# Expert weights by register and by a fourth place, and the closing projections in two parts: one change in a two-block network kernel

## What was changed

In the first experts the weights get four places (`WR`) where outputs and hidden rows keep three; a copy now waits for the addition two tiles back rather than for the one just before it. In the second experts W2 is no longer copied: TensorE reads the expert's offset into a register of its own and takes W2 where it lies; a place of W1 comes free at `h_ready` and no longer at `y_ready`. At the end a closing projection of the second half has two parts, over the first seven head pairs (`project_pairs`) and over the last pair (`project_last`); the scores of the last chunk alternate between the two heads. The diff, cut:

```diff
+    WR, LEAD = 4, 2
...
-        wt = sb("weights", [P, R, STRIDE0])
+        wt = sb("weights", [P, WR, STRIDE0])
...
-                    mm = nc.tensor.matmul(bank[:, H_BANK + u, i * P:(i + 1) * P], wt[:, u, i * P:(i + 1) * P],
...
+                    mm = nc.tensor.matmul(bank[:, Y_BANK + u, 0:D], hT[:, u, i * P:(i + 1) * P], wt[:, j % WR, W2_AT + i * D:W2_AT + (i + 1) * D],
...
             def fetch(j, at):
-                nc.vector.tensor_copy(wt[:, j % R, :], WB[:, bass.ds(at, STRIDE0)]).then_inc(w_ready, 1)
-
-            for j in range(R - 1):
+                nc.vector.tensor_copy(wt[:, j % WR, :], WB[:, bass.ds(at, STRIDE0)]).then_inc(w_ready, 1)
+
+            for j in range(LEAD):
                 fetch(j, weights_of(j))
-            ahead = weights_of(R - 1)
+            ahead = weights_of(LEAD)
             for j in range(SLOT_TILES0):
-                if j + R - 1 < SLOT_TILES0:
-                    if j:
-                        dve.wait_ge(y_out, j)
-                    fetch(j + R - 1, ahead)
-                if j + R < SLOT_TILES0:
-                    ahead = weights_of(j + R)
+                if j + LEAD < SLOT_TILES0:
+                    if j + LEAD >= WR:
+                        dve.wait_ge(y_out, j + LEAD - WR + 1)
+                    fetch(j + LEAD, ahead)
+                if j + LEAD + 1 < SLOT_TILES0:
+                    ahead = weights_of(j + LEAD + 1)
                 dve.wait_ge(y_ready, j + 1)
                 dve.wait_ge(x_turned, j // TPC + 1)
-                nc.vector.tensor_tensor(slots[:, j, :], bank[:, Y_BANK + j % R, 0:D], wt[:, j % R, B2_AT:B2_AT + D], ALU.add).then_inc(y_out, 1)
+                nc.vector.tensor_tensor(slots[:, j, :], bank[:, Y_BANK + j % R, 0:D], wt[:, j % WR, B2_AT:B2_AT + D], ALU.add).then_inc(y_out, 1)
...
                     nc.scalar.activation(hT[:, u, i * P:(i + 1) * P], bank[:, H_BANK + u, i * P:(i + 1) * P], ACT.Relu,
-                                         bias=wt[:, u, B1_AT + i:B1_AT + i + 1]).then_inc(h_out, 1)
+                                         bias=wt[:, j % WR, B1_AT + i:B1_AT + i + 1]).then_inc(h_out, 1)
...
-        w2 = sb("w2", [P, R, HB * D])
...
-            def made(j):
+            def weights_of(j):
+                return pe.value_load(r.weight_at[0:1, j:j + 1], min_val=0, max_val=(EXPERTS - 1) * r.hidden)
+
+            def made(j, at):
                 u = j % R
                 pe.wait_ge(h_out, j + 1)
-                pe.wait_ge(w2_ready, j + 1)
                 if j >= R:
                     pe.wait_ge(y_out, j - R + 1)
                 for i in range(HB):
-                    mm = nc.tensor.matmul(bank[:, Y_BANK + u, 0:D], hT[:, u, i * P:(i + 1) * P], w2[:, u, i * D:(i + 1) * D],
+                    mm = nc.tensor.matmul(bank[:, Y_BANK + u, 0:D], hT[:, u, i * P:(i + 1) * P], W2[:, bass.ds(at + i * D, D)],
                                           start=(i == 0), stop=(i == HB - 1))
                 mm.then_inc(y_ready, 1)
 
+            pe.wait_ge(k.experts_in, 32)
             turn(0)
             turn(1)
             hidden(0)
             for j in range(SLOT_TILES):
+                at = weights_of(j)
                 if j % TPC == 1 and j // TPC + 2 < NT:
                     turn(j // TPC + 2)
                 if j + 1 < SLOT_TILES:
                     hidden(j + 1)
-                made(j)
+                made(j, at)
...
         def _(dve):
             dve.wait_ge(k.experts_in, 32)
+            def weights_of(j):
+                return dve.value_load(r.weight_at[0:1, j:j + 1], min_val=0, max_val=(EXPERTS - 1) * r.hidden)
+
+            ahead = weights_of(0)
             for j in range(SLOT_TILES):
-                u = j % R
-                at = dve.value_load(r.weight_at[0:1, j:j + 1], min_val=0, max_val=(EXPERTS - 1) * r.hidden)
                 if j >= R:
-                    dve.wait_ge(y_ready, j - R + 1)
-                nc.vector.tensor_copy(w1[:, u, :], W1[:, bass.ds(at, r.hidden)]).then_inc(w1_ready, 1)
-                nc.vector.tensor_copy(w2[:, u, :], W2[:, bass.ds(at, HB * D)]).then_inc(w2_ready, 1)
+                    dve.wait_ge(h_ready, j - R + 1)
+                nc.vector.tensor_copy(w1[:, j % R, :], W1[:, bass.ds(ahead, r.hidden)]).then_inc(w1_ready, 1)
+                if j + 1 < SLOT_TILES:
+                    ahead = weights_of(j + 1)
...
         head_of = lambda s: s // 2 % 2
-        keys_of = lambda s: s // G * 2 + s % 2
...
-                rows = head_rows(head_of(s))
-                at = keys_of(s) * P
+                h, kt = tile_of(n, s)
+                rows = head_rows(h)
+                at = kt * P
...
+                coupled = n == NCHUNKS - 1
+                pe.wait_ge(p_ready, n * S + G * g + (2 + 2 * half if coupled else 3 + half))
                 kt = 2 * g + half
                 for j in range(4):
                     q, h = divmod(j, 2)
-                    s = G * g + 2 * h + half
+                    s = G * g + (2 * half + h if coupled else 2 * h + half)
                     mm = nc.tensor.matmul(bank[32 * j:32 * j + 32, O_BANK, 0:HALF], values[pair % 2][:, kt, h, :],
                                           probs[:, s % PR, q * HALF:(q + 1) * HALF], start=(kt == 0), stop=(kt == NK - 1),
                                           tile_position=(0, 32 * j), skip_group_check=True)
...
             def project(i):
-                c = i - QC
                 pe.wait_ge(k.attn_scaled, i + 1)
-                if c < 0:
-                    pe.wait_ge(m_out, NCHUNKS * UNITS)
-                else:
-                    pe.wait_ge(gated, QC)
-                    pe.wait_ge(last_scaled, c + 1)
+                pe.wait_ge(m_out, NCHUNKS * UNITS)
                 for t in range(TPC):
                     at = i * CHUNK + t * P
-                    to = bank[:, project_bank(i), t * P:(t + 1) * P]
-                    if c < 0:
-                        mm = nc.tensor.matmul(to, attnT[:, at:at + P], w.woT[:, :], start=True, stop=True)
-                    else:
-                        nc.tensor.matmul(to, attnT[0:ROWS, at:at + P], w.woT[0:ROWS, :], start=True, stop=False)
-                        mm = nc.tensor.matmul(to, last_rows[:, c, t % 2 * P:(t % 2 + 1) * P], w.wo_last[:, t // 2, :],
-                                              start=False, stop=True)
+                    mm = nc.tensor.matmul(bank[:, project_bank(i), t * P:(t + 1) * P], attnT[:, at:at + P], w.woT[:, :], start=True, stop=True)
+                mm.then_inc(projected, 1)
+
+            def project_pairs(c):
+                pe.wait_ge(k.attn_scaled, QC + c + 1)
+                pe.wait_ge(gated, QC)
+                if c:
+                    pe.wait_ge(last_scaled, c)
+                for t in range(TPC):
+                    at = (QC + c) * CHUNK + t * P
+                    nc.tensor.matmul(bank[:, project_bank(QC + c), t * P:(t + 1) * P], attnT[0:ROWS, at:at + P], w.woT[0:ROWS, :],
+                                     start=(t == 0), stop=False, skip_group_check=True)
+
+            def project_last(c):
+                pe.wait_ge(last_scaled, c + 1)
+                for t in range(TPC):
+                    mm = nc.tensor.matmul(bank[:, project_bank(QC + c), t * P:(t + 1) * P], last_rows[:, c, t % 2 * P:(t % 2 + 1) * P],
+                                          w.wo_last[:, t // 2, :], start=False, stop=True, skip_group_check=True)
                 mm.then_inc(projected, 1)
...
             ending = {(NCHUNKS - 2, 18 + 4 * i): (project, i) for i in range(QC)}
             ending.update({(NCHUNKS - 1, 6 + 2 * c): (spread_sums, c) for c in range(QC - 1)})
-            ending.update({(NCHUNKS - 1, 16 + 5 * c): (project, QC + c) for c in range(QC - 1)})
+            ending.update({(NCHUNKS - 1, 15 + 4 * c): (project_pairs, c) for c in range(QC)})
+            ending.update({(NCHUNKS - 1, 17 + 4 * c): (project_last, c) for c in range(QC - 1)})
...
             for half in range(2):
                 weigh(n, S // G - 1, half)
             spread_sums(QC - 1)
-            project(2 * QC - 1)
+            project_last(QC - 1)
```

More of the change, by code:

```diff
@@ L619, in hidden @@
                 for i in range(HB):
-                    mm = nc.tensor.matmul(bank[:, H_BANK + u, i * P:(i + 1) * P], wt[:, u, i * P:(i + 1) * P],
+                    mm = nc.tensor.matmul(bank[:, H_BANK + u, i * P:(i + 1) * P], wt[:, j % WR, i * P:(i + 1) * P],
                                           slotsT[:, j // TPC % TR, j % TPC * P:(j % TPC + 1) * P], start=True, stop=True)
@@ L629, in made @@
                 for i in range(HB):
-                    mm = nc.tensor.matmul(bank[:, Y_BANK + u, 0:D], hT[:, u, i * P:(i + 1) * P], wt[:, u, W2_AT + i * D:W2_AT + (i + 1) * D],
+                    mm = nc.tensor.matmul(bank[:, Y_BANK + u, 0:D], hT[:, u, i * P:(i + 1) * P], wt[:, j % WR, W2_AT + i * D:W2_AT + (i + 1) * D],
                                           start=(i == 0), stop=(i == HB - 1))
@@ L1204, in sorted_experts @@
```

(10 more changed lines are left out.)

## What the kernel has to compute

```python
# block 0: top-2 of 8 experts, hidden 256
for e in range(8):
    h = relu(xs @ W1[e] + b1[e]); ye = h @ W2[e] + b2[e]
    y = y + (e_sorted == e)[:, None] * ye
# block 1: top-1 of 8 experts, hidden 512, no biases
for e in range(8):
    h = relu(x @ W1[e]); y = h @ W2[e]
    out = out + gate[..., e:e + 1] * y
# block 1: softmax attention, 16 heads of width 8, 2048 keys
attn = softmax(einsum('bqhd,bkhd->bhqk', q, k))
out = einsum('bhqk,bkhd->bqhd', attn, v).reshape(b, s, 128)
s = out @ wo.T
x = x + s * silu(experts(xn))
```

## The kernel as it stood

| what | us |
|---|---|
| median of 3 runs (lowest to highest) | 1801.45 (1799.94 to 1804.24) |
| the profiled execution's own time | 1806.11 |
| its span | 1804.4 |
| busy: TensorE matmul / weight load | 1603.7 / 628.7 |
| busy: VectorE / ScalarE / GpSimd | 1532.8 / 1344.7 / 419.1 |
| first experts, 158.5 to 250.5: TensorE / VectorE / ScalarE busy | 85.49 / 56.17 / 53.62 of 92.00 |
| second experts, 480 to 569: TensorE / VectorE / ScalarE busy | 80.58 / 43.27 / 40.37 of 89.00 |

### Its profile

The page is one execution under the profiler, slowest core; times in us unless marked ns, Lnnn a source line. Parts: engine busy times, 40 slices in busy tenths (PEclk is TensorE's granted clock), DMA queues, the critical chain, the costliest instruction groups (busy, mean ns, idle before and its releaser), DMA issues.

```text
span 1804.4 us, 39731 instructions
## 1 busy us (share of the span) xinstructions
PE 1603.7 (89%) x15479; PEld 628.7 (35%) x15479; DVE 1532.8 (85%) x1816; ACT 1344.7 (75%) x2636; POOL 419.1 (23%) x805
## 2 busy tenths in 40 slices
PE   6794989365598999999999999999999999999998
PEld 5453853254495222222222222222222222222224
DVE  4762637758845999999999999999999999999983
ACT  3112647315442698999999999999999999999995
POOL 3372027426300002223132021420111202101020
PEclk9896989757797799999999999999999999999999
DMA  7214121303031001011011010110101101101111
GB/s 247 62 53 129 56 60 52 116 10 86 15 56 39 4 6 29 15 30 31 13 30 24 12 24 6 25 22 8 23 9 21 25 5 25 18 12 24 30 30 42
DMA packets 89579, 68.66 MB, mean 38 GB/s; under 512 B 32176, under 2 KB 78032, under 8 KB 89392
## 3 DMA queue, kind: packets, MB, share of 16 engines
q1 hardware_dynamic: 77872, 48.00, 10.7%
q0 software_dynamic: 11520, 18.12, 4.8%
HBM read 25.20 MB, written 23.18 MB: 27 GB/s over the span
## 4 chain that ended last, share of the span: by engine, by line
DVE 56%; PE 6%; issue 4%; DMA 2%; SPq 1%; POOL 0%; ACT 0%; POOLq 0%; DVEq 0%
DVE at_tops L1730 55%; PE bank L1602 2%; PE bank L1618 2%; DMA at_shiftT<-at_shift 1%; DMA queries<-at_shiftT 1%; DVE at_neg L1723 1%; PE bank L1590 0%; SPq L1441 0%; PE bank L1638 0%; PE bank L1636 0%; PE bank L1639 0%; SPq L1350 0%; DVE inverses L1336 0%; PE bank L1647 0%; SPq L1454 0%
## 5 line engine op out<-in xcount | busy, mean ns | idle before, releaser
L1730 DVE TENSOR_REDUCE at_tops<-bank 128x1 f32<-128x1024 f32 x1024 | 1171.4, 1215 | 15.9 <-PE bank L1590 15.1
L1692 ACT ACTIVATE experts_then_probs<-bank 128x512 f32<-128x512 f32 x2048 | 1104.9, 599 | 102.9 <-PE bank L1602 83.0
L1590 PE MATMUL bank<-keys,queries 64*128 64x512 bf16 x2048 | 631.5, 389 | 26.6 <-DVE at_tops L1730 21.2
L1618 PE MATMUL bank<-experts_then_probs,values 128*32 128x256 f32 x8192 | 642.2, 391 | 0.0
L1602 PE MATMUL bank<-queries,keys 64*128 64x512 bf16 x2048 | 623.9, 383 | 5.9 <-DMA queries<-at_shiftT 5.9
L1618 PEld LDWEIGHTS bank<-experts_then_probs,values 128*32 128x32 f32 x8192 | 167.9, 108 | 413.2 <-ACT experts_then_probs L1692 341.0
L1602 PEld LDWEIGHTS bank<-queries,keys 64*128 64x128 bf16 x2048 | 123.0, 93 | 424.3 <-ACT experts_then_probs L1692 385.6
L1509 POOL CAST at_shift<-at_neg 128x8 bf16<-128x8 f32 x64 | 12.2, 191 | 921.7 <-DVE at_neg L1723 921.7
L1590 PEld LDWEIGHTS bank<-keys,queries 64*128 64x128 bf16 x2048 | 116.4, 94 | 74.3 <-DVE at_tops L1730 68.6
L870 POOL DMA_DIRECT2D keys<-operand_parts x168 | 86.7, 524 | 1.4 <-issue 1.3
L289 POOL DMA_INDIRECT sorted_pairs<-g_rows,pair_slot x64 | 62.0, 969 | 45.2 <-DVE pair_slot L534 26.0
(11 more groups left out here) (257 smaller groups left out, 1385.0 us busy)
## 6 DMA issues: line engine op xcount, KB each, us to landing
queries<-operand_parts SPq DMA_DIRECT2D x192, 32.0 KB
keys<-operand_parts POOLq DMA_DIRECT2D x168, 32.0 KB
sorted_pairs<-zeros SPq DMA_DIRECT2D x16, 288.0 KB, 3.3
xnT<-at_sumsT SPq DMA_DIRECT2D x240, 8.0 KB
ep_slots<-sorted_pairs SPq DMA_DIRECT2D x4, 768.0 KB, 7.9
made_of_pairs<-ep_slots SPq DMA_DIRECT2D x4, 768.0 KB, 3.7
queries<-at_shiftT SPq DMA_DIRECT2D x192, 2.0 KB
sorted_tokens<-zeros SPq DMA_DIRECT2D x8, 312.0 KB, 3.4
```

Of the source, the lines that this page charges most:

```text
L1590: mm = nc.tensor.matmul(bank[:, unit_bank(u) + a % WIDE, :], queries[pair % 2][rows, at:at + P], keys[pair % 2][rows, kb * CHUNK:(kb + 1) ...
L1618: mm = nc.tensor.matmul(bank[32 * j:32 * j + 32, O_BANK, 0:HALF], values[pair % 2][:, kt, h, :], probs[:, s % PR, q * HALF:(q + 1) * HALF] ...
L1692: nc.scalar.activation(probs[:, s % PR, :], bank[:, bank_of(n, s), :], ACT.Exp).then_inc(p_ready, 1)
L1730: nc.vector.tensor_reduce(tops[:, m % 2, h * TPC + qt, kb // WIDE:kb // WIDE + 1], bank[:, at:at + WIDE, :].rearrange("p b n -> p (b n)"), ...
```

## On the chip

New time over old: 0.9898, so faster.

| what | before | after |
|---|---|---|
| median of 4 runs (lowest to highest), us | 1802.22 (1799.94 to 1804.24) | 1783.91 (1781.58 to 1785.79) |
| span of the profiled execution, us | 1804.4 | 1779.9 |
| first experts, first copy to the last addition's start | 93.5 | 83.3 |
| second experts, first turn to the last W2 matmul's start | 84.8 | 78.0 |
| end, last sums' copy to the end of the last addition | 8.55 | 6.11 |

The ratio after to before is 0.9898, with a 95% interval of 0.9881 to 0.9915: 15 to 21 us faster, 18.3 by the medians. The kernel before has one run more here than in its own table. The three stretches that the change touches give 10.2 + 6.8 + 2.4 = 19.4 us in the two traces. The profiled execution of before was a long one (1806.11 us), that of after a short one (1781.58 us), which is why their spans differ by more.

The account below looks back on a forecast made before the run. It took VectorE's tight round to bound the first experts, TensorE the second, and the last projection's matmuls the end. 5 + 3.5 - 2 + 1.7, about 8 us, was lowered to 6.5 us less: 1795.0 us, range 1787 to 1804.

Parts of the forecast that it names:

- The wait of a weight copy for VectorE's own last addition: First experts: a fourth weight place lets the copy ask for an older addition; 0.10 us from about 54 tiles, about 5 us less.
- Leaving out the W2 copy: Second experts: removes TensorE's waits for W1, at most 4.4 us; taken as 3.5 us less.
- the register reads: Second experts: TensorE reads a register for each of 39 tiles, mostly covered by queued work; charged 0.05 us each, 2 us.
- Half of the last projection ahead: End: four of the last projection's eight matmuls move ahead, so VectorE's product waits less; 1.7 us less.
- Seven half insertions of closing projections between the last chunk's scores against three whole ones, with alternating heads: Last chunk of attention: the insertions cost about as much as alternating heads can return; nothing net.
- TensorE running dry at every register read: Second experts, strongest way to be slower: 39 times up to 0.72 us, 28 us, about 1819 us; slower by over 0.2%: 0.15.

## Afterwards

### Why the prediction was wrong

It forecast 6.5 us less, 1795.0 us in a range of 1787 to 1804; measured were 1783.91, 18.3 us less. The direction and the three places were right; the sizes of the terms were not, in two of the three above all.

**The wait of a weight copy for VectorE's own last addition was taken at 0.10 us in 54 of 72 tiles, 5 us; it was worth 10 us.** This failed, and it is the main miss and the main cause of the outcome. The prediction read the wait as the gap from the addition's end to the copy's start, 0.13 us. The price is read from start to start: 0.42 us with the wait, 0.21 without, since the copy then starts while the addition's record still runs. The prediction also held its 5 us for an upper reading and took 1.7 us off its sum for that, where the term was only half of what came. From addition to addition the stage's mean went from 1.21 to 1.07 us, times 71 is 9.7 of the 10.2 us. The 55 rounds without a transposition (the turning of tokens on TensorE) gave 8.5 us of it, 0.155 each; the 16 with one gave 1.1, and nine of these got longer, from 1.22 to 1.33 us. The round did not shrink by the full 0.21 us: between 190 and 210 us TensorE is busy all the time after, and had 0.8 us free before. The first experts' part alone took 0.9935 of the time before; with the fourth place but the old wait the ratio was 0.9992. This agrees with the Trainium skill, page "VectorE: DVE Perf Modes", section "The DRAIN you can't avoid", where it says that a next operation that is not held (by where its operands start) starts earlier. The same section of the Trainium skill says of a chain of copies that a semaphore after each "costs nothing extra"; here a wait on the operation just issued cost 0.21 us a tile, and the measurement decides.

**Leaving out the W2 copy was taken at 3.5 us, the register reads at 2 us: 1.5 us net; the stage gave 6.8.** Both terms were mis-sized. The reads cost 0.8 us: at three of 39 a read took about 1 us and TensorE ran out of work, while the other 36 (0.30 us in the median) were covered by the work queued on it, and a steady tile takes 1.79 us before and after. The gain was under-sized because the waits were taken by themselves. TensorE's matmuls waited 4.4 us for weight copies before, and all of it went; so did what hung on the waits. After the last one, of 2.0 us, matmuls ran at half speed (eight weight loads in 1.81 us, not 0.97), which cost about 1.7 us. And TensorE reached full speed 5.6 us behind the stage's start and not 9.2, which spared about 1.2 us (twelve weight loads in 2.69 us before, in 1.54 after). With the reads' 0.8 us against them these make 6.5 of the 6.8 us. The prediction also said that VectorE mostly waits in this stage, which is true of the mean and not of the first 20 us. There a copy beside one of GpSimd's longer memsets takes 2.1 us, against 0.41 after the last, and two copies a tile are more than TensorE's 1.79 us. With the copy kept and all else changed, TensorE waited again and the stage took 83.5 us, against 77.2 without the copy; with the copy in place the stage took 83.2 to 84.8 us in four traces, without it 77.2 and 78.0. So leaving it out gave 5.2 to 7.6 us, and the half speed behind the last wait, which two of the four traces don't show, is part of the spread. The Trainium skill, page "GPSIMD Engine Reference", section "1. Specifications", lists GpSimd's SBUF interfaces as shared with VectorE; the 2.1 against 0.41 us agree with that.

**Half of the last projection ahead was taken at 1.7 us; it gave 2.35.** That fewer matmuls are left to wait for was right. The size hangs on TensorE's clock, which the prediction did not ask for. Before, the eight matmuls took 0.45 us each with what surrounds them, at a granted clock of 0.57; the four that stayed took 0.31, at 1.00. The prediction halved the slow time. In five traces with the old closing code the eight took from 2.12 us (clock 1.00) to 3.85 (clock 0.50), so at the full clock the four moved ahead are worth 2.12 - 1.26, about 0.9 us, and the rest of the 2.35 is that the clock was at half in the trace before. Against those five traces the end, from the last sums' copy to the last addition's end, is 1.0 to 2.7 us shorter. Whether the new code always has the full clock there is not shown: it has one trace, and this part was not run alone.

**Seven half insertions of closing projections between the last chunk's scores against three whole ones, with alternating heads: nothing net.** Right in size: 24.31 against 24.46 us for the last chunk. Two scores of different heads take 0.39 us together, 0.21 less than two of one head, and the 6.4 us of waits are close to the 6.0 of before, though four insertions came to the three. This part was read from the two traces and not run alone.

**TensorE running dry at every register read, about 1819 us:** it did so at three of 39, for 0.8 us.

### What to carry to other kernels

A wait on an engine's own last instruction is priced from start to start, with and without the wait, and not by the gap in the timeline; where one more buffer moves that wait to an older instruction, it is nearly free. A mean says little of a stage's beginning: look at the first 20 us on their own, above all where GpSimd writes while VectorE copies, and take copies off VectorE there. A wait of TensorE of some 2 us can cost a half-speed stretch behind it, as it did here in two of four traces, so the removal of a wait may return more than its length. Before matmuls are priced from a row, look at the granted clock of that row, and in more than one trace: the same closing code took 2.12 and 3.85 us.

### What the runs showed of the hardware that was not expected

- VectorE starts a copy 0.21 us after the start of a 0.29 us addition where it needn't wait for it, and 0.42 us after with the wait.
- The same 128 x 512 copy takes 0.41 us alone and 2.10 us beside a memset of 3 partitions x 2048 on GpSimd; one that began in the middle of the memset ended 0.28 us behind it all the same.
- Of 39 register reads on TensorE 36 took 0.30 to 0.56 us and left the tile's 1.79 us unchanged; three took 0.93 to 1.03 us and cost 0.2 to 0.3 us each.
- After the 2.0 us wait for a copy, TensorE ran at half speed in two traces (the stage took 84.8 us) and not in two others (83.2 and 83.5 us).
